# Layernorm sums moved from VectorE to ScalarE, and a difference tile spread over four places, in a fused attention and feed-forward block

## The diff under test

The row sum and the sum of squares are taken by two ScalarE activations with an accumulator, in place of a reduction and a multiply on VectorE; the variance becomes E[x²] + eps - mean². What the two activations write goes to a tile that nobody reads, the v tile of the previous block, whose columns of ones are written again at the start of each iteration. In the mixing, the difference that GpSimd computes goes to four places of `pk2[1]` in turn, in place of one.

```diff
+    lnsink = [None]
     def ln_stats(xap, waits):
-        t1 = cop("vector", lambda e: e.reduce_sum(ssum[:, :], xap, axis=mybir.AxisListType.X),
-                 waits=list(waits), tok=True)
-        cop("vector", lambda e: e.tensor_scalar(nmt[:, :], ssum[:, :], -1.0 / D, None, ALU.mult))
-        cop("vector", lambda e: e.scalar_tensor_tensor(
-            scr[:, :], xap, nmt[:, :], xap, ALU.add, ALU.mult, accum_out=svt[:, :]),
-            waits=[buf.get("scr")])
-        t4 = cop("vector", lambda e: e.tensor_scalar(vart[:, :], svt[:, :], 1.0 / D, EPS,
-                                                     ALU.mult, ALU.add), tok=True)
-        buf["scr"] = t4
+        sink = lnsink[0]
+        t1 = cop("scalar", lambda e, sink=sink: e.activation(
+            out=sink, in_=xap, func=AF.Identity, accum_out=ssum[:, :]),
+            waits=list(waits), tok=True)
+        t2 = cop("scalar", lambda e, sink=sink: e.activation(
+            out=sink, in_=xap, func=AF.Square, accum_out=svt[:, :]), tok=True)
+        cop("vector", lambda e: e.tensor_scalar(nmt[:, :], ssum[:, :], -1.0 / D, None, ALU.mult),
+            waits=[t1])
+        cop("vector", lambda e: e.tensor_scalar(vart[:, :], svt[:, :], 1.0 / D, EPS,
+                                                ALU.mult, ALU.add), waits=[t2])
+        cop("vector", lambda e: e.tensor_scalar(svt[:, :], nmt[:, :], nmt[:, :], None, ALU.mult))
+        t4 = cop("vector", lambda e: e.tensor_sub(vart[:, :], vart[:, :], svt[:, :]), tok=True)
         t5 = cop("scalar", lambda e: e.activation(out=sdt[:, :], in_=vart[:, :], func=AF.Sqrt),
                  waits=[t4], tok=True)
...
     for it in range(niter):
...
+        lnsink[0] = vext[1 - par][:, 0:2048].bitcast(F32)
+        onesap = bass.AP(vext[par][:, :].tensor, 64, [[4160, 128], [65, 64]])
+        ones_restore = cop("vector", lambda e, a=onesap: e.memset(a, 1.0),
+                           waits=[kv_cons[par]], tok=True)
...
         for ci in range(8):
             off = BS * ci
-            tdc = cop("gpsimd", lambda e, off=off: e.tensor_sub(
-                pk2[1][:, 0:BS - 1], hfm[:, off + 1:off + BS], hfm[:, off:off + BS - 1]),
+            mo = 511 * (ci % 4)
+            tdc = cop("gpsimd", lambda e, off=off, mo=mo: e.tensor_sub(
+                pk2[1][:, mo:mo + BS - 1], hfm[:, off + 1:off + BS], hfm[:, off:off + BS - 1]),
                 waits=t_h2r + [buf.get(("pk", 1)), h2l_cons,
-                               t_mixk[-2] if t_mixk else None], tok=True)
+                               t_mixk[2 * (ci - 4)] if ci >= 4 else None], tok=True)
...
```

More of the change, by code:

```diff
@@ L300, in build_core @@
     pendingA = None
+    ones_restore = None
     for it in range(niter):
@@ L391, in build_core @@
                 tev = cop("scalar", lambda e, oap=oap, bk=bk: e.copy(oap, pb[bk][:, :]),
-                          waits=[tmm] + t_vones, tok=True)
+                          waits=[tmm, ones_restore], tok=True)
                 bank_free[bk] = tev
@@ L569, in build_core @@
             off = BS * ci
-            tdc = cop("gpsimd", lambda e, off=off: e.tensor_sub(
-                pk2[1][:, 0:BS - 1], hfm[:, off + 1:off + BS], hfm[:, off:off + BS - 1]),
+            mo = 511 * (ci % 4)
+            tdc = cop("gpsimd", lambda e, off=off, mo=mo: e.tensor_sub(
+                pk2[1][:, mo:mo + BS - 1], hfm[:, off + 1:off + BS], hfm[:, off:off + BS - 1]),
                 waits=t_h2r + [buf.get(("pk", 1)), h2l_cons,
-                               t_mixk[-2] if t_mixk else None], tok=True)
-            txr = cop("vector", lambda e, off=off, ci=ci: e.scalar_tensor_tensor(
-                qx[:, off + 1:off + BS], pk2[1][:, 0:BS - 1], murb[:, ci:ci + 1],
+                               t_mixk[2 * (ci - 4)] if ci >= 4 else None], tok=True)
+            txr = cop("vector", lambda e, off=off, ci=ci, mo=mo: e.scalar_tensor_tensor(
+                qx[:, off + 1:off + BS], pk2[1][:, mo:mo + BS - 1], murb[:, ci:ci + 1],
                 hfm[:, off:off + BS - 1], ALU.mult, ALU.add),
                 waits=[tdc, t_mrc] + t_sc_all, tok=True)
-            txk = cop("vector", lambda e, off=off, ci=ci: e.scalar_tensor_tensor(
-                ax[:, off + 1:off + BS], pk2[1][:, 0:BS - 1], mukb[:, ci:ci + 1],
+            txk = cop("vector", lambda e, off=off, ci=ci, mo=mo: e.scalar_tensor_tensor(
+                ax[:, off + 1:off + BS], pk2[1][:, mo:mo + BS - 1], mukb[:, ci:ci + 1],
                 hfm[:, off:off + BS - 1], ALU.mult, ALU.add),
```

## The computation

```python
# x: (32, 2048, 1024) float32; 16 heads of 64; banded attention with a window of 512
x = x + layernorm(attn(layernorm(x), Wq, bq, Wk, bk, Wv, bv, Wo, bo))
x = x + layernorm(ffn(layernorm(x), W_r, W_k, W_v, mu_r, mu_k))

def layernorm(x, eps=1e-5):          # over the last axis, 1024 long
    m = mean(x); v = var(x)
    return (x - m) / sqrt(v + eps)

def ffn(x):                          # x_prev is x shifted by one position
    xr = mu_r * x + (1 - mu_r) * x_prev
    xk = mu_k * x + (1 - mu_k) * x_prev
    return sigmoid(xr @ W_r) * (square(relu(xk @ W_k)) @ W_v)
```

## Where the time went without the edit

| | before |
|---|---|
| time, median of 2 runs | 5707.71 us (5705.13 to 5710.29) |
| the profiled execution's own time | 5697.55 us |
| its span on the slowest core | 5695.6 us |
| TensorE busy (matmul) | 3172.6 us (56%) |
| VectorE busy | 3097.5 us (54%) |
| ScalarE busy | 1531.7 us (27%) |
| GpSimd busy | 1031.1 us (18%) |
| chain that ended last, by engine | VectorE 34%, TensorE 30%, ScalarE 10% |
| `ln_stats` lines on that chain | L249 6%, L246 4% |
| load of an x tile, issue to landing | 4.0 us (median) |

### Its profile

One profiled execution on the slowest core, in us unless ns is written; L12 is line 12 of the kernel. 1 busy time (PEld: TensorE's weight loads), 2 busy tenths in 40 slices (PEclk: granted clock), 3 DMA queues, 4 the chain that ended last, 5 costly groups with the idle time before them and its releaser, 6 DMA issues.

```text
span 5695.6 us, 52389 instructions; the slowest of 8 cores (5676.6 to 5695.6 us)
## 1 busy us (share of the span) xinstructions
PE 3172.6 (56%) x11840; PEld 1233.9 (22%) x11840; DVE 3097.5 (54%) x3929; ACT 1531.7 (27%) x2881; POOL 1031.1 (18%) x900
## 2 busy tenths in 40 slices
PE   0345828557273764728646383773737367373673
PEld 0112203223021221313222131221312122131221
DVE  2465555555466554554557455554555665465554
ACT  0030503305021240512403142250412215142150
POOL 0011211212111121211211122121211112122121
PEclk9956558576685857658576665856668585675856
DMA  6513022030221302113030311302113130311301
GB/s 194 154 34 96 20 63 85 30 106 13 72 77 48 100 23 80 46 57 91 30 94 33 85 56 45 104 10 87 52 49 100 45 104 1 89 60 45 104 8 59
DMA packets 251411, 376.81 MB, mean 66 GB/s; under 512 B 149730, under 2 KB 149730, under 8 KB 251108
## 3 DMA queue, kind: packets, MB, share of 16 engines
q1 hardware_dynamic: 185060, 163.72, 11.1%
q0 software_dynamic: 33792, 134.22, 7.5%
q10 hardware_dynamic: 32256, 75.51, 3.4%
HBM read 264.33 MB, written 75.50 MB: 60 GB/s over the span
## 4 chain that ended last, share of the span: by engine, by line
DVE 34%; PE 30%; ACT 10%; issue 9%; POOL 6%; DMA 5%; SPq 3%; DVEq 1%; ACTq 1%; POOLq 0%
PE pb L467 8%; ACT pk L439 7%; DVE scr L249 6%; PE pb L432 5%; DVE ybuf L479 4%; PE pb L381 4%; DVE ssum L246 4%; PE pb L642 4%; PE pb L617 4%; POOL ybuf L543 3%; SPq L173 3%; POOL pk L450 2%; DVE qx L585 2%; DVE qx L574 2%; DVE ax L578 2%
## 5 line engine op out<-in xcount | busy, mean ns | idle before, releaser
L479 DVE RECIPROCAL ybuf<-pb 1x512 bf16<-1x512 f32 x256 | 858.0, 3352 | 744.7 <-PE pb L467 736.5
L617 PE MATMUL pb<-WS,qx 128*128 128x512 bf16 x1024 | 299.8, 458 | 1499.7 <-DVE qx L585 1215.0
L439 ACT ACTIVATE pk<-pb,neg 128x512 bf16<-128x512 f32 (+3 forms) x1792 | 945.2, 527 | 281.2 <-PE pb L432 26.2
L432 PE MATMUL pb<-qx,krot 64*128 64x512 bf16 (+3 forms) x1792 | 674.9, 432 | 310.3 <-ACT pk L439 254.5
L467 PE MATMUL pb<-pk,vext 128*65 128x128 bf16 (+3 forms) x2368 | 521.5, 403 | 78.4 <-POOL pk L454 34.3
L255 ACT ACTIVATE sdt<-vart 128x1 f32<-128x1 f32 x256 | 51.9, 203 | 1841.1 <-DVE vart L252 1840.8
L617 PEld LDWEIGHTS pb<-WS,qx 128*128 128x128 bf16 x1024 | 111.6, 113 | 1684.6 <-issue 1620.2
L454 POOL TENSOR_TENSOR pk<-pk,tri4s 128x512 bf16<-128x512 bf16 x256 | 294.1, 1149 | 747.2 <-ACT pk L439 747.2
L450 POOL TENSOR_TENSOR pk<-pk,tri0s 128x512 bf16<-128x512 bf16 x192 | 220.7, 1150 | 1107.5 <-ACT pk L439 1107.5
L330 PE MATMUL pb<-hfm,Wwq 128*128 128x512 bf16 x1024 | 236.7, 385 | 274.4 <-DMA hfm<-hstage 227.4
L467 PEld LDWEIGHTS pb<-pk,vext 128*65 128x65 bf16 x2368 | 308.7, 170 | 254.2 <-issue 170.4
(11 more groups left out here) (89 smaller groups left out, 3785.0 us busy)
## 6 DMA issues: line engine op xcount, KB each, us to landing
xsl<-x SPq DMA_DIRECT2D x128, 512.0 KB, 4.0
WS<-wo_bf POOLq DMA_DIRECT2D x16, 2048.0 KB, 11.4
WS<-wr_bf POOLq DMA_DIRECT2D x16, 2048.0 KB, 18.5
WS<-wk_bf POOLq DMA_DIRECT2D x16, 2048.0 KB, 10.2
WS<-wv_bf POOLq DMA_DIRECT2D x16, 2048.0 KB, 10.5
out<-ybuf ACTq DMA_DIRECT2D x64, 512.0 KB, 2.7
hstage<-htm ACTq DMA_DIRECT2D x64, 256.0 KB, 2.6
cosb<-cosd SPq DMA_DIRECT2D x64, 256.0 KB, 6.2
```

Of the source, the lines that this page charges most:

```text
L432: qlo=qlo, qhi=qhi: e.matmul(pb[bk][:, qlo:qhi], ksrc[po:po + 64, BS * md + 128 * tc:BS * md + 128 * (tc + 1)], qx[po:po + 64, BS * md + q ...
L439: texp = cop("scalar", lambda e, bk=bk, c=c, qlo=qlo, qhi=qhi, pku=pku: e.activation(out=pku[:, BS * c + qlo:BS * c + qhi], in_=pb[bk][:, ...
L479: t_rc = cop("vector", lambda e, rb=recipb[uslot], ub=ub: e.reciprocal(rb, pb[ub][64:65, :]), waits=[t_av, buf.get(("recip", uslot)), prev ...
L617: ins = e.matmul(pb[bk][:, :], qx[:, BS * ci + 128 * tj:BS * ci + 128 * (tj + 1)], WS[1][:, D * ci + BS * hh:D * ci + BS * (hh + 1)], star ...
```

## Forecast, written ahead of the run

VectorE was taken to set the pace where the change acts. Terms 5.5 + 4 + 1.7 + 4 - 0.8 = 14.4 us, times 16 iterations, 230 us, gave 5,480 us, range 5,390 to 5,610 us.

## Measured

The edit saved 2.4% of the run time.

| | before | after |
|---|---|---|
| median of all runs | 5723.16 us (5689.08 to 5738.52, 10 runs) | 5609.69 us (5571.06 to 5664.57, 11 runs) |
| ratio to before | 1 | 0.9763, 95% interval 0.9731 to 0.9796 |
| the profiled execution's own time | 5697.55 us | 5577.46 us |
| its span on the slowest core | 5695.6 us | 5575.8 us |

The medians take in executions in which the cores of one die showed a lower granted clock and ran over 1% longer; the ratios and the profiles leave these out.

A forecast was written before the change was run, and what follows sets the result against it.

The forecast's parts named there:

- the main cause: Layernorms: ScalarE starts the next tile's passes while VectorE normalizes this one, about 3.6 us a tile; a lone tile gains nothing.
- 2.5 us for the two passes: Layernorms: estimated time of both ScalarE passes over a tile, with accumulator reads and semaphores.
- The layernorms of the attention sum: Four layernorms of the attention half's output (18 us): about 3.6 us a tile saves 5.5 us an iteration.
- Those of the next input: Four layernorms (21 us): saves 4 us, since each tile load takes 4 us and holds back tiles 2 and 3.
- Those after the output projection: Scratch tile no longer waits for GpSimd's addition; about 5.1 us a tile saves 1.7 us.
- the last stage: Last layernorm stage: next evacuations follow in VectorE's order, nothing overlaps, and 0.8 us is lost.
- the mixing of a block with its shifted self: 0.92 us one-column operation stalls beside GpSimd's subtraction; spreading that over four places removes about 4 us an iteration.
- The strongest way to end slower: Square and square root share no table: two 1.283 us loads per layernorm, 657 us, time about 6,130 us.

## Afterwards

### Why the prediction came out right in sign and range, and about twice too large in size

The forecast was 5,480 us with a range of 5,390 to 5,610 us, and the kernel took 5609.69 us in the median, 0.3 us inside the range; that it lies inside is luck. The direction and the main cause were right. The size was not: 230 us were forecast, 119.8 us came in the profiles.

**The main cause of the gain is overlap.** With the two sums on ScalarE, the next tile's sums run while VectorE still normalizes this one. In the four layernorms of the input plus the attention output (the attention sum), the changed kernel starts the next tile's sum (ACT L249) before the normalizing operation (DVE L565) and has a tile every 3.7 us:

```profile
2420.76 1.06 ACT L249 ACTIVATE vext<-ybuf 128x1024 f32<-128x1024 f32 x1
2420.98 0.81 DVE L565 TENSOR_SCALAR htm<-ybuf,nmt,rst 128x1024 bf16<-128x1024 f32 x1
...
2424.43 1.06 ACT L249 ACTIVATE vext<-ybuf 128x1024 f32<-128x1024 f32 x1
2424.66 0.81 DVE L565 TENSOR_SCALAR htm<-ybuf,nmt,rst 128x1024 bf16<-128x1024 f32 x1
```

In the kernel before, the next sum (L246) stood behind the normalizing operation (L555) on VectorE, and a tile took 4.7 to 4.9 us:

```profile
2832.01 0.81 DVE L555 TENSOR_SCALAR htm<-ybuf,nmt,rst 128x1024 bf16<-128x1024 f32 x1
2832.92 1.22 DVE L246 TENSOR_REDUCE ssum<-ybuf 128x1 f32<-128x1024 f32 x1
...
2836.92 0.81 DVE L555 TENSOR_SCALAR htm<-ybuf,nmt,rst 128x1024 bf16<-128x1024 f32 x1
```

When the first pass of every layernorm was made to wait for the normalizing operation before it, with the passes left on ScalarE, the attention sum and the layernorms of the next input grew by 6.75 us an iteration, about 100 us in all, and the kernel took 5691.2 us in span against 5575.8 us after and 5695.6 us before. What the change gained besides, 6.1 us an iteration, was then offset by the 4.0 us that it loses in its last stage and 1.6 us elsewhere. A tile's own chain did not get shorter. Two passes of 1,057 ns with reads of 186 ns, and two more small VectorE operations, are no faster than the 1,220 and 1,284 ns that VectorE took. The prediction said so, and its 2.5 us for the two passes is what the trace shows (2529.85 to 2532.34 us in one tile).

**The three layernorm gains, term by term.** The layernorms of the attention sum were to save 5.5 us an iteration and saved 4.84; the tile times that the prediction names, 4.5 to 4.8 us before and 3.6 us after, give 3.6 to 4.8 us for four tiles and not 5.5. Those of the next input were to save 4 and saved 4.41; here the ScalarE passes for the first tile run during the mixing, and the third waits 0.96 us for its load, as expected. Those after the output projection were to save 1.7 and saved 1.65.

**The term that failed: the last stage, the four layernorms of the feed-forward output.** The prediction had it lose 0.8 us, on the ground that the next evacuations follow in VectorE's order and nothing overlaps. It lost 4.12 us. The store of a finished tile is issued by ScalarE and waits for GpSimd's 2.34 us addition. Before, nothing but a square root stood behind it on ScalarE's list, and that had time. After, the next tile's two passes stand behind it, and each of three tiles starts 1.34 us late. With the store moved behind the next tile's square root, and nothing else changed, the stage fell from 31.42 to 27.63 us and the span from 5575.8 to 5512.1 us. So about 61 us, half of what the change brought, were lost to the order of one engine's list. The prediction looked at what VectorE does in order and not at what ScalarE has to do in order.

**The second mis-sized term: the mixing of a block with its shifted self.** It was to save about 4 us and saved 1.99. That the 0.92 us one-column operation of VectorE stalls beside GpSimd's subtraction was read rightly, but spreading the difference over four places does not take the stall away: it only lets GpSimd start earlier, and then the 0.75 us operation waits instead of the one-column one (1,178 ns in the mean; the one-column operation fell from 920 to 222 ns). With seven of eight subtractions left out the mixing took 19.98 us, 3.92 us less than after. With the mixing put back as before, it took 25.94 us again and the span was 5603.8 us, so this part is worth about 30 us, and the layernorm part the other 90 us.

**The strongest way to end slower did not happen.** It was that squares and square roots need different tables, so that every layernorm pays two loads. ScalarE's table loads were 65 before and 65 after, 32 of them for 256 layernorms' square roots.

The sum can be closed: 14.4 us an iteration were forecast; 3.3 us were missed in the last stage (4.12 - 0.8), 2.0 in the mixing, 0.7 in the attention sum, 0.7 elsewhere, and 0.4 came on top in the next input. 14.4 - 3.3 - 2.0 - 0.7 - 0.7 + 0.4 = 8.1 us; the stages show 8.03. The prediction took this 16 times; the profiles show it 15 times. Where the 0.7 us elsewhere were lost stays open.

One source is not shown by a run of its own. Freeing the scratch tile from GpSimd's addition is the likely source of the 1.65 us after the output projection: that stage kept its gain when the overlap was taken away (15.63 us), and in the kernel before the multiply into the scratch tile had waited 2.4 us an iteration for that addition.

### What to carry to other kernels

Here, moving work to an idle engine was paid by overlap and not by that engine's speed. So ask whether it can start the next tile while the old engine finishes this one. Then read the receiving engine's list from top to bottom: every wait on it, a DMA issue above all, now stands ahead of the work that was moved, and a store that could wait there without harm before now holds up all of it. Where two engines make each other stand still, as VectorE and GpSimd did here, giving one a head start can merely move the stall; count the sum of both.

### What the runs showed of the hardware

**A stalled DMA issue holds its engine.** ScalarE's sum passes started 1.34 us after their tile was complete, behind a store that waited for GpSimd's addition, though no pass needed that addition's output. With the store later on the list, VectorE's product released the pass, and the kernel's span fell by 63.7 us.

**VectorE and GpSimd take turns, even for one column.** A VectorE operation on a single column took 0.92 us beside a GpSimd subtraction and 0.22 us away from it, and the long one 1.34 us against 0.75. GpSimd was held as well: its subtraction took 1,287 ns in the mean, and 1,030 ns where no VectorE operation ran beside it. It does not hold for every pair: VectorE's products of the last stage, which read PSUM and SBUF, took 0.69 us under GpSimd's 2.34 us addition, and 0.69 us away from it. This is what the Trainium skill states in "SBUF — State Buffer", section "SBUF: two separate sides": an operation of VectorE with two SBUF inputs and a GpSimd operation that reads SBUF take a shared port pair in turn, each for its whole instruction. The trace agrees within about 0.2 us: the 1.34 us operation ended 0.54 us behind GpSimd's subtraction, and away from it takes 0.75 us.

**The price of a ScalarE sum.** A pass over 1,024 columns took 1,057 ns, and its accumulator read 186 ns, where VectorE's own read took 82 ns. The Trainium skill, "ScalarE: Activation LUTs", section "What ACT_TABLE_LOAD costs", gives 186 ns and 0.833 ns a column for an activation with immediate scale and bias, an estimate of 1,039 ns for this pass; the trace agrees within 2%. The read comes on top of that.
